# Routing weights of a mixture of experts: two fp32r terms, held twice and spread in the two row halves of the array, instead of three bf16 terms

## The chip, the cores and the metric

The kernel runs on all eight NeuronCores of one Trainium2 chip. Each core computes one element of a batch of eight; the weights are the same for all and there is no exchange between cores. The metric is the device time of the slowest core in microseconds (us); lower is better. A core has five engines that run side by side and wait for each other through semaphores: TensorE (PE: it loads a stationary operand, "PEld" in the profile, and streams a moving one past it), VectorE (DVE), ScalarE (ACT), GpSimd (POOL) and SyncE (SP), which here only issues DMAs.

## The reference

Two decoder layers on `x` (8 x 128 x 128): linear attention, cross attention, a mixture of experts, retention, a second cross attention and a ternary feed-forward layer, each added to `x`. The change lies in the mixture of experts:

```python
def _L0_ffn_ref(hidden_states, Wr, br, Wg_s, bg_s, Wu_s, bu_s, Wd_s, bd_s, Wg, bg, Wu, bu, Wd, bd):
    H, I, E, K = (128, 64, 32, 8)
    ...
    aff = jax.nn.sigmoid(jnp.dot(x.astype(jnp.float32), Wr) + br)
    top_v, top_i = jax.lax.top_k(aff, K)
    top_w = top_v / (jnp.sum(top_v, axis=-1, keepdims=True) + 1e-09)
    w_full = w_full.at[jnp.arange(T)[:, None], top_i].set(top_w)
    shared = jnp.dot(silu(jnp.dot(x, Wg_s) + bg_s) * (jnp.dot(x, Wu_s) + bu_s), Wd_s) + bd_s
    gate = silu(jnp.einsum('th,ehi->eti', x, Wg) + bg[:, None, :])
    up = jnp.einsum('th,ehi->eti', x, Wu) + bu[:, None, :]
    down = jnp.einsum('eti,eih->eth', gate * up, Wd) + bd[:, None, :]
    routed = jnp.einsum('te,eth->th', w_full, down)
```

There are 32 experts of width 64 and 128 tokens on each core. Every expert is computed for every token; `w_full` holds each token's eight weights and zeros elsewhere.

## The kernel before

It is one hand-written program per engine; within an engine the instructions run in the order of the text, and the semaphores are set and awaited by hand. Operands of all stages lie in SBUF at once, and all weights are loaded by a list of DMAs that SP issues at the start.

The experts stage holds everything transposed: partitions are the inner units (two experts of 64, a pair, fill 128), and the free dimension is the 128 tokens. The 16 pairs make four quads (`j` = 0 to 3); `j` = 4 (`QUADS`) is the shared expert, 64 units wide. For each quad:

- PE, `hidden("wg", j)` and `hidden("wu", j)` (from line 589): four 128x128 fp32 products each into one PSUM bank (1 and 2 in turn for gate, 3 and 4 for up). An fp32 product is two load-and-multiply instructions, an fp32r or bf16 product one.
- ACT, `silus(j)` (line 1201): SiLU of the gate, one instruction per pair.
- DVE, `hidden(j, ...)` (L930): up plus bias, times SiLU, one instruction per pair, into `hid`.
- PE, `spread(j)` (L602): the routing weight of each pair's experts is copied onto the 64 partitions of each expert, by multiplying a 0/1 matrix `sel` (stationary) with the transposed weights `w_T` (moving). Four products of 128 tokens fill one bank, 5 or 6.
- DVE, `weighted(j)` (L966): `hw = hid * spread`, one instruction of 128x512.
- PE, `experts_out(j)` (L614): four fp32 products of `hw` with the down weights, all added up in bank 7. The last quad's are written out at L648.

Ahead of the spreads, DVE finds the eight largest affinities and the weights (L943 to L964). Since `w_T` and `sel` are bf16, the weights are split in three bf16 terms, side by side in `w_3` (128 tokens x 96), between the instructions of `hidden(0, ...)`. PE turns `w_3` round with `ident_b` (96 x 128, bank 0), and ACT copies the result to `w_T` (bf16, L1214) and `w_f` (fp32, L1215). `w_f` is multiplied with the down bias, which lies three times under itself in 96 rows (L643); beside it stands the shared expert's product of 64 rows (L642). `sel` (96 rows x 2048) and `ident_b` are made by ACT in `repeater` (L1130, L1131), in the first cross attention.

The order on PE around the spreads is the text of lines 622 to 650: quads 0 to 2 of gate and up, the residual into bank 7, the turned weights, gate 3, spread 0 and 1, up 3, the shared gate and up, out 0, spread 2, out 1, spread 3, the shared output, the bias, out 2, out 3. On DVE it is `hidden(1)`, `hidden(2)`, `weighted(0)`, `weighted(1)`, `hidden(3)`, `hidden(QUADS)`, `weighted(2)`, `weighted(3)`.

Products whose operands lie in 64 partitions only are found elsewhere too. In the cross attentions, `halves` are the partitions 0 to 63 and 64 to 127; `guard` (L457, fp32r, moving 248 columns) and `scores` (L472 and L475, fp32) multiply in the two halves in turn, each into another bank.

Of the kernel before, what the change touches and what calls it, by code (L numbers as in the profile page):

```python
# [28 lines left out]
F32 = mybir.dt.float32  # L29
F32R = mybir.dt.float32r  # L30
BF16 = mybir.dt.bfloat16
U8 = mybir.dt.uint8
ACT = mybir.ActivationFunctionType
# [3 lines left out]
S, D = 128, 128  # L37
# [6 lines left out]
E, EI, TOPK = 32, 64, 8  # L44
EPAIRS = E // 2
QUADS = EPAIRS // 4
# [8 lines left out]
BANK = 512  # L55
# [15 lines left out]
LIN, NLIN = columns(("wk", D), ("wq", D), ("wv", D), ("block", 128), ("wo", D), ("experts", E))  # L71
# [7 lines left out]
DOWN, NDOWN = columns(("bd", D), ("wd_s", D), ("wd", EPAIRS * D))  # L79
# [47 lines left out]
def build_program():  # L127
# [13 lines left out]
    with ctx:  # L141
        def sb(name, shape, dt=F32):
            return ctx.enter_context(nc.sbuf_tensor(name, shape, dt))

        s = {name: ctx.enter_context(nc.semaphore(name)) for name in SIGNALS}
# [4 lines left out]
        con, lin, rows = sb("con_sb", [128, NCON]), sb("lin_sb", [128, NLIN]), sb("rows_sb", [128, NROWS])  # L150
        bias = sb("bias_sb", [128, NBIAS])
        xat0, moe, down = sb("xat0_sb", [128, NXAT0]), sb("moe_sb", [128, NMOE]), sb("down_sb", [128, NDOWN])
# [28 lines left out]
        ak, ak_r = sb("ak", [128, PAIRS[0], KEYS]), sb("ak_r", [128, PAIRS[0], KEYS], F32R)  # L181
        h_hi, h_lo = sb("h_hi_sb", [D, S], F32R)[:], sb("h_lo_sb", [D, S], F32R)[:]

        wv_hi, wv_lo = sb("wv_hi", [128, 2 * BANK], F32R), sb("wv_lo", [128, 2 * BANK], F32R)

        def layers(name, rows, heads, n):

# [14 lines left out]
        def cut(i, n=1):  # L202
            return arena[:, i * BANK:(i + n) * BANK]
# [2 lines left out]
        aff, rep, wn = (sb(n, [S, E]) for n in ("aff", "rep", "wn"))  # L206
        top, tsum = sb("top", [S, TOPK]), sb("tsum", [S, 3])

        w_rest, w_3, w_T = sb("w_rest", [S, E]), sb("w_3", [S, 3 * E], BF16), sb("w_T", [3 * E, S], BF16)
        w_f, sel, ident_b = sb("w_f", [3 * E, S]), sb("sel", [3 * E, E, EI], BF16), sb("ident_b", [128, 128], BF16)  # L210
        si, hid, hw = (cut(4 * i, 4).rearrange("p (j t) -> p j t", j=4) for i in range(3))
        si_s, hid_s = sb("si_s", [EI, S]), sb("hid_s", [EI, S])

# [2 lines left out]
        r_even, r_odd = ([cut(2 * n + i).rearrange("p (h t) -> p h t", h=4) for i in range(2)] for n in (3, 4))  # L216
        r_heads = (r_even, r_odd)
        SCORES = (2, 3, 5, 6)
        r_a, r_v = cut(10, 2), sb("r_v", [S, RH * D])
        gsum, gvar, gx, gsq, gln, grs = (sb(n, [S, w]) for n, w in (  # L220
            ("gsum", GROUPS), ("gvar", GROUPS), ("gx", D), ("gsq", D), ("gln", GROUPS), ("grs", GROUPS)))
# [12 lines left out]
        def bank(i, n=BANK, rows=slice(0, 128)):  # L234
            return psum[rows, i * BANK:i * BANK + n]

        def part(tile, table, name, i=0, n=None):
            lo, w = table[name]
            return tile[:, lo + i:lo + i + (w if n is None else n)]
# [15 lines left out]
        def each(t, n):  # L255

            return t.rearrange("p (k o) -> p k o", o=1).to_broadcast([t.shape[0], t.shape[1], n])

        ident = part(con, CON, "ident")
# [55 lines left out]
        def _(pe):  # L315
            mm, tr = nc.tensor.matmul, nc.tensor.transpose

            def one(out, w, m):

                return mm(out, w, m, start=True, stop=True)  # L320
# [57 lines left out]
            halves = [slice(HD * h, HD * h + HD) for h in range(2)]  # L378
# [190 lines left out]
            for b, name in ((3, "k"), (4, "ks")):  # L569
                for p in range(PAIRS[1]):  # L570
                    last = one(bank(b)[:, p * S2:(p + 1) * S2], part(xat1, XAT1, name, p * 128, 128), c1T[:])
# [17 lines left out]
            def hidden(name, j):  # L589

                b, done, used = ((1, "mo_gate", "mo_silu"), (3, "mo_up", "mo_h"))[name == "wu"]
                if j >= 2:
                    pe.wait_ge(s[used], 4 * (j - 1))
                if j < QUADS:
                    for i in range(4):
                        p = 4 * j + i
                        last = one(bank(b + j % 2)[:, i * S:(i + 1) * S], part(moe, MOE, name, p * 128, 128), hT[:])
                else:
                    last = one(bank(b + j % 2, S, slice(0, EI)), part(moe, MOE, name + "_s"), hT[:])
                last.then_inc(s[done], 1)  # L600

            def spread(j):  # L602

                if j == 0:
                    pe.wait_ge(s["mo_wt_out"], 1)
                if j >= 2:
                    pe.wait_ge(s["mo_hw"], j - 1)
                for i in range(4):
                    p = 4 * j + i
                    last = one(bank(5 + j % 2)[:, i * S:(i + 1) * S],  # L610
                               sel[:, 2 * p:2 * p + 2, :].rearrange("k e i -> k (e i)"), w_T[:])
                last.then_inc(s["mo_spread"], 1)

            def experts_out(j):  # L614
# [10 lines left out]
            pe.wait_ge(s["bias_ok"], 3)  # L625
            lay(bank(7, D), resb[2][:])
            pe.wait_ge(s["mo_w"], 1)
            one(bank(0, S, slice(0, 3 * E)), w_3[:], ident_b[:]).then_inc(s["mo_wt"], 1)
            hidden("wg", 3)
            spread(0)  # L630
            spread(1)
            hidden("wu", 3)
            hidden("wg", QUADS)
            hidden("wu", QUADS)
            experts_out(0)
            spread(2)
            experts_out(1)
            spread(3)

            pe.wait_ge(s["mo_wt_out"], 2)  # L640
            pe.wait_ge(s["mo_h"], 4 * QUADS + 1)
            mm(bank(7, D), hid_s[:], part(down, DOWN, "wd_s")[0:EI, :], start=False, stop=False, skip_group_check=True)  # L642
            mm(bank(7, D), w_f[:], part(down, DOWN, "bd")[0:3 * E, :], start=False, stop=False, skip_group_check=True)  # L643
            experts_out(2)
            pe.wait_ge(s["mo_hw"], QUADS)
            for i in range(4):
                j = QUADS - 1
                last = mm(bank(7, D), hw[:, j, i * S:(i + 1) * S], part(down, DOWN, "wd", (4 * j + i) * D, D),  # L648
                          start=False, stop=(i == 3), skip_group_check=True)
# [22 lines left out]
            for i, b in enumerate(SCORES):  # L672
# [3 lines left out]
                for p in range(2):  # L676
                    h = 2 * (i // 2) + p
# [4 lines left out]
            for i in range(len(SCORES)):  # L682
                pe.wait_ge(s["re_ad"], i + 1)
                for p in range(2):
                    h = 2 * (2 * (i // 2) + p) + i % 2
# [48 lines left out]
        def _(dve):  # L734
# [12 lines left out]
            def mul(out, a, b):  # L747
                return V.tensor_tensor(out, a, b, ALU.mult)  # L748
# [184 lines left out]
            def signal(ins):  # L933

                ins.then_inc(s["v_link"], 1)
                links[0] += 1
                return links[0]
# [15 lines left out]
            hidden(0, (1,))  # L953
            dve.wait_ge(s["v_link"], max(total, taken))
            share_ = (wn[:], tsum[:, 2:3])
            parts = [w_3[:, i * E:(i + 1) * E] for i in range(3)]
            first = signal(V.tensor_scalar(parts[0], *share_, None, ALU.mult))
            hidden(0, (2,))
            dve.wait_ge(s["v_link"], first)
            second = [signal(V.scalar_tensor_tensor(out=out, in0=share_[0], scalar=share_[1], in1=parts[0], op0=ALU.mult,  # L960
                                                    op1=ALU.subtract)) for out in (parts[1], w_rest[:])][-1]
            hidden(0, (3,))
            dve.wait_ge(s["v_link"], second)
            V.tensor_tensor(parts[2], w_rest[:], parts[1], ALU.subtract).then_inc(s["mo_w"], 1)  # L964

            def weighted(j):  # L966
                dve.wait_ge(s["mo_spread"], j + 1)
                dve.wait_ge(s["mo_h"], 4 * (j + 1))
                mul(hw[:, j, :], hid[:, j, :], bank(5 + j % 2)).then_inc(s["mo_hw"], 1)

            quad = range(4)
            hidden(1, quad)
# [105 lines left out]
        def _(act):  # L1078
# [48 lines left out]
            def repeater():  # L1127

                act.wait_ge(s["block_in"], 16)
                A(ident_b[:], ident, ACT.Copy)  # L1130
                A(sel[:], each(part(lin, LIN, "experts")[0:3 * E, :], EI), ACT.Copy).then_inc(s["sel_ok"], 1)  # L1131

            def absolutes():

# [76 lines left out]
            for j in range(3):  # L1211
                silus(j)
            act.wait_ge(s["mo_wt"], 1)
            A(w_T[:], bank(0, S, slice(0, 3 * E)), ACT.Copy).then_inc(s["mo_wt_out"], 1)  # L1214
            A(w_f[:], bank(0, S, slice(0, 3 * E)), ACT.Copy).then_inc(s["mo_wt_out"], 1)  # L1215
            silus(3)
            silus(QUADS)

# [115 lines left out]
def _constants():  # L1334
    f = np.float32
    i = np.arange(128)
    diff = i[:, None] - i[None, :]
    out = {"ident": np.eye(128, dtype=f), "experts": np.tile(np.eye(E, dtype=f), (3, 1)),
           "block": (i[:, None] // 8 == i[None, :] // 8).astype(f),
           "decay": np.where(diff >= 0, f(GAMMA) ** np.maximum(diff, 0).astype(f), 0).astype(f)}  # L1340

    inv = (1.0 / 10000.0 ** (np.arange(0, ROT, 2, dtype=f) / f(ROT))).astype(f)
    ang = (np.arange(S, dtype=f)[None, :] * np.tile(np.repeat(inv, 2), 2)[:, None]).astype(f)
    out["cosA"] = np.cos(ang)
    out["sinA"] = np.sin(ang) * np.where(i % 2 == 0, -1, 1)[:, None]

    ang = (np.arange(S2, dtype=f)[None, :] * np.tile(inv, 4)[:, None]).astype(f)
    out["cosX"] = np.cos(ang)
    out["sinX"] = np.sin(ang) * np.where(i % HD < HD // 2, -1, 1)[:, None]
    return out  # L1350


def _layout(a):
# [4 lines left out]
    def pack(table, n, **parts):  # L1358
        t = np.zeros((128, n), f)
        for name, w in parts.items():  # L1360
            lo, width = table[name]
            w = np.asarray(w).reshape(-1, width)
            t[0:w.shape[0], lo:lo + width] = w
        return t
# [9 lines left out]
    for name, key in (("bq", "L0_attn_bq"), ("g_x0", "L0_xattn_g_x"), ("b_x0", "L0_xattn_b_x"), ("g_l0", "L0_xattn_g_l"),  # L1374
# [17 lines left out]
        "moe": pack(MOE, NMOE, wr=a["L0_ffn_Wr"], wg_s=a["L0_ffn_Wg_s"], wu_s=a["L0_ffn_Wu_s"],  # L1392
                    wg=a["L0_ffn_Wg"].transpose(1, 0, 2).reshape(D, -1),
                    wu=a["L0_ffn_Wu"].transpose(1, 0, 2).reshape(D, -1)),
        "down": pack(DOWN, NDOWN, bd=np.concatenate([a["L0_ffn_bd"]] * 3), wd_s=a["L0_ffn_Wd_s"],
                     wd=a["L0_ffn_Wd"].reshape(EPAIRS, 128, D).transpose(1, 0, 2).reshape(128, -1)),
    }
    wk = a["L1_xattn_Wkv"][:, 0:512]
# [24 lines left out]
```

## Time and profile before

| what | value |
|---|---|
| median of 3 runs | 113.14 us (113.09 to 113.54) |
| the profiled execution, its own time | 112.77 us |
| its span on the slowest core (core 3), first to last instruction | 111.2 us |
| spans of the eight cores | 106.9 to 111.2 us |
| busy: PE, PEld, DVE, ACT, POOL | 98.3, 76.5, 53.9, 48.8, 29.2 us |
| share of the chain that ended last: PE, DMA, DVE | 64%, 9%, 8% |

The time lies 1.57 us over the span, for what goes on ahead of the first and behind the last instruction. The chain that ended last is followed back from the last instruction, at each step to what released it; a piece of it names an engine and a line. In the chain an instruction counts from the end of the one before it to its own end. The end of a multiply is modelled: it lies some 0.17 us after its last column has gone in. Most helpers of PE share line 320, so there the operands tell the operations apart.

### The profile page before, as it was taken

The page shows a single profiled execution, that of the slowest core. Times are in us where ns is not written, and L with a number is a line of the kernel's source. Part 1 is how long each engine was busy: PE and PEld are TensorE (multiplying, and loading weights), DVE is VectorE, ACT ScalarE, POOL GpSimd, SP SyncE. Part 2 cuts the span into 40 slices and gives each one's busy share as a digit, 9 for nine tenths or more (in the row PEclk, how much of TensorE's full clock was granted, in tenths as well). Part 3 has the DMA queues.
Part 4 walks back from the last instruction along what each step waited for, and adds up shares of the span by engine and source line. Part 5 has one row for each costly group of instructions (what it writes and reads, how often), then busy time and mean ns, then how long its engine had stood idle before and what let it go on. Part 6 is the DMA issues. An engine that isn't in the chain of part 4 may idle for free.

```text
span 111.2 us, 2208 instructions; the slowest of 8 cores (106.9 to 111.2 us)
## 1 busy us (share of the span) xinstructions
PE 98.3 (88%) x705; PEld 76.5 (69%) x705; DVE 53.9 (48%) x171; ACT 48.8 (44%) x103; POOL 29.2 (26%) x34
## 2 busy tenths in 40 slices
PE   4875684799999999998999998998999998979990
PEld 1364641697688989983999892993953775974480
DVE  3255076137676623162488724473655397132332
ACT  1305292134349664247976300089920343830080
POOL 0130064200000000027999405987302100001000
PEclk9999999769999999999999999999999999999999
DMA  1999999999999521000000000000000000000000
GB/s 55 145 235 200 287 360 356 323 321 293 339 321 310 226 86 44 0 0 6 0 0 3 0 0 0 6 3 0 0 0 0 0 6 0 0 0 9 0 0 24
DMA packets 2875, 11.01 MB, mean 99 GB/s; under 512 B 440, under 2 KB 1456, under 8 KB 2224
## 3 DMA queue, kind: packets, MB, share of 16 engines
q1 hardware_dynamic: 2720, 10.79, 32.3%
q8 instruction: 6, 0.10, 0.3%
q10 hardware_dynamic: 144, 0.09, 0.3%
q14 instruction: 5, 0.04, 0.1%
HBM read 10.81 MB, written 0.07 MB: 98 GB/s over the span
## 4 chain that ended last, share of the span: by engine, by line
PE 64%; DMA 9%; DVE 8%; issue 6%; SPq 4%; ACT 4%; POOL 1%; POOLq 1%; DVEq 0%; ACTq 0%
PE psum L320 32%; DMA mrow<-mask 9%; PE psum L507 5%; PE psum L505 4%; PE psum L486 3%; PE psum L619 3%; PE psum L526 3%; SPq L289 2%; PE psum L472 2%; SPq L285 2%; PE psum L475 2%; PE psum L686 2%; PE psum L457 2%; PE psum L340 1%; PE psum L518 1%
## 5 line engine op out<-in xcount | busy, mean ns | idle before, releaser
L320 PE MATMUL psum<-warm_b 128*128 128x512 bf16 (+1 forms) x70 | 18.9, 405 | 1.7 <-DVE warm_b L773 1.5
L1259 POOL TENSOR_TENSOR rstd<-ag,half_n 128x1 f32<-128x1 f32 x6 | 3.3, 554 | 40.4 <-DVE ag L758 36.2
L320 PEld LDWEIGHTS psum<-warm_b 128*128 128x128 bf16 x70 | 7.1, 106 | 8.9 <-issue 4.5
L507 PE MATMUL psum<-v_l,p_l 128*128 128x65 f32 x48 | 9.3, 275 | 0.0
L505 PE MATMUL psum<-v_c,p_c 120*128 120x65 f32 x48 | 8.9, 267 | 0.0
L1084 ACT ACT_TABLE_LOAD x6 | 7.7, 1283 | 2.5 <-DVE v L789 2.4
L320 PE MATMUL psum<-hT,moe_sb 128*128 128x128 f32 (+1 forms) x68 | 8.4, 278 | 0.0
L861 DVE TENSOR_REDUCE nmax<-psum 128x4 f32<-128x992 f32 x6 | 7.2, 1192 | 2.5 <-PE psum L457 2.4
L320 PE MATMUL psum<-hT,xat_sb 128*128 128x128 f32 x48 | 7.5, 327 | 0.8 <-DVE hT L896 0.8
L320 PEld LDWEIGHTS psum<-hT,xat_sb 128*128 128x128 f32 x48 | 7.1, 239 | 1.4 <-issue 1.4
L320 PEld LDWEIGHTS psum<-hT,moe_sb 128*128 128x128 f32 (+1 forms) x68 | 7.8, 189 | 0.1
L505 PEld LDWEIGHTS psum<-v_c,p_c 120*128 120x128 f32 x48 | 7.6, 191 | 0.4
L507 PEld LDWEIGHTS psum<-v_l,p_l 128*128 128x128 f32 x48 | 7.3, 191 | 0.0
L748 DVE TENSOR_TENSOR arena<-psum,rows_sb 128x512 f32<-128x512 f32 (+1 forms) x8 | 4.5, 558 | 4.1 <-PE psum L320 4.1
L1275 POOL TENSOR_TENSOR wv_lo<-xat_sb,wv_hi 128x512 fp32r<-128x512 f32 x3 | 3.8, 1269 | 9.1 <-ACT wv_hi L1110 9.1
L320 PEld LDWEIGHTS psum<-hT,ret_sb 128*128 128x128 f32 x48 | 5.4, 192 | 0.6 <-issue 0.6
L1229 ACT ACTIVATE arena<-psum 64x512 f32<-64x512 f32 x2 | 1.2, 594 | 10.5 <-PE psum L320 10.5
L320 PE MATMUL psum<-hT,ret_sb 128*128 128x128 f32 x48 | 5.6, 276 | 0.1
L930 DVE SCALAR_TENSOR_TENSOR arena<-psum,con_sb,arena 128x128 f32<-128x128 f32 x16 | 4.7, 342 | 1.9 <-ACT arena L1208 1.9
L879 DVE RECIPROCAL rsum<-psum 128x4 f32<-128x4 f32 (+1 forms) x8 | 1.4, 177 | 8.3 <-PE psum L507 8.3
L472 PE MATMUL psum<-aq,ak 64*120 64x128 f32 x48 | 5.2, 294 | 0.0
L852 DVE CAST ak_r<-psum 128x512 fp32r<-128x512 f32 (+1 forms) x4 | 2.2, 559 | 6.0 <-PE psum L320 5.9
(220 smaller groups left out, 203.8 us busy)
## 6 DMA issues: line engine op xcount, KB each, us to landing
xat_sb<-xat SPq DMA_DIRECT2D x4, 512.0 KB, 10.0
ret_sb<-ret SPq DMA_DIRECT2D x1, 2048.0 KB, 29.9
xat_sb<-xat SPq DMA_DIRECT2D x1, 1280.0 KB, 17.1
down_sb<-down SPq DMA_DIRECT2D x1, 1152.0 KB, 25.8
moe_sb<-moe SPq DMA_DIRECT2D x1, 1104.0 KB, 20.8
moe_sb<-moe SPq DMA_DIRECT2D x1, 1024.0 KB, 24.2
rows_sb<-rows SPq DMA_DIRECT2D x1, 632.0 KB, 13.4
ffn_sb<-ffn SPq DMA_DIRECT2D x1, 512.0 KB, 13.3
```

What stands on the lines that cost most here:

```text
L320: return mm(out, w, m, start=True, stop=True)
L472: mm(bank(b + h, rows=slice(0, S2))[:, i * S:(i + 1) * S], ak[half, p, 0:S2], aq[half, p, :], start=(i == 0), stop=False, skip_group_check ...
L486: last = mm(split(bank(b + h), 2), ones_r[:], wide(m[:, 2 * h * S:2 * (h + 1) * S], 2), start=False, stop=True, skip_group_check=True)
L505: mm(out, p_c[u % 2][:, at:at + S], v_c[a][:, 4 * u + j, :], start=(n == 0), stop=False, skip_group_check=True)
L507: last = mm(out, p_l[u % 2][:, at:at + S], v_l[a][:, 4 * u + j, :], start=False, stop=True, skip_group_check=True)
L526: last = mm(bank(2, D), o_t[:, p, :], part(w, table, "o", p * D, D), start=(a == 0 and p == 0), stop=(p == PAIRS[a] - 1), skip_group_check ...
L619: mm(bank(7, D), hw[:, j, i * S:(i + 1) * S], part(down, DOWN, "wd", (4 * j + i) * D, D), start=False, stop=False, skip_group_check=True)
L748: return V.tensor_tensor(out, a, b, ALU.mult)
L861: V.tensor_reduce(split(out, 2), src.rearrange("p b (h k) -> p b h k", h=2), AX_X, ALU.max, negate=True).then_inc(s["at_max"], 1)
L930: V.scalar_tensor_tensor(out=out, in0=up, scalar=b, in1=g, op0=ALU.add, op1=ALU.mult)\
L1084: A(warm[:, at:at + 1], ones_f[0:1, 0:1], func)
L1275: P.tensor_tensor(wv_lo[:, at], part(tile, table, "v", i * BANK, BANK), wv_hi[:, at].bitcast(F32), ALU.subtract).then_inc(s["wv_lo"], 1)
```

## The change

The weights are split in two terms of type fp32r instead of three of bf16. Both terms are written twice: `w_2` has 128 columns, (high, low, high, low) of 32 each, so that after the turn each half of 64 partitions holds high and low. `sel` is now 128 rows of fp32r and lies in the memory of `wv`, which the first cross attention no longer needs by then. A spread product multiplies 64 rows: of each pair of products one uses partitions 0 to 63 and the other 64 to 127, and they go to two banks. `spread(0)` is now the spreads of quads 0 and 1, `spread(1)` those of 2 and 3 (banks 0 and 2, so it also waits for the SiLU of quad 3); each signals once. In PE's order `spread(0)` stands behind up 3, `spread(1)` between out 0 and out 1. The bias product has 64 rows instead of 96.

```diff
-        w_rest, w_3, w_T = sb("w_rest", [S, E]), sb("w_3", [S, 3 * E], BF16), sb("w_T", [3 * E, S], BF16)
-        w_f, sel, ident_b = sb("w_f", [3 * E, S]), sb("sel", [3 * E, E, EI], BF16), sb("ident_b", [128, 128], BF16)
+        w_2, w_T, w_f = sb("w_2", [S, 4 * E], F32R), sb("w_T", [4 * E, S], F32R), sb("w_f", [2 * E, S])
+        sel, ident_r = wv[:].rearrange("p (e i) -> p e i", e=E), sb("ident_r", [128, 128], F32R)
...
+        SPREAD = (5, 6, 0, 2)
...
-            def spread(j):
-
-                if j == 0:
+            def spread(two):
+
+                if two:
+                    pe.wait_ge(s["mo_wt_out"], 2)
+                    pe.wait_ge(s["mo_silu"], 4 * QUADS)
+                else:
                     pe.wait_ge(s["mo_wt_out"], 1)
-                if j >= 2:
-                    pe.wait_ge(s["mo_hw"], j - 1)
                 for i in range(4):
-                    p = 4 * j + i
-                    last = one(bank(5 + j % 2)[:, i * S:(i + 1) * S],
-                               sel[:, 2 * p:2 * p + 2, :].rearrange("k e i -> k (e i)"), w_T[:])
+                    for h, half in enumerate(halves):
+                        j = 2 * two + h
+                        p = 4 * j + i
+                        last = one(bank(SPREAD[j])[:, i * S:(i + 1) * S],
+                                   sel[half, 2 * p:2 * p + 2, :].rearrange("k e i -> k (e i)"), w_T[half, :])
                 last.then_inc(s["mo_spread"], 1)
...
-            one(bank(0, S, slice(0, 3 * E)), w_3[:], ident_b[:]).then_inc(s["mo_wt"], 1)
+            one(bank(0, S), w_2[:], ident_r[:]).then_inc(s["mo_wt"], 1)
             hidden("wg", 3)
+            hidden("wu", 3)
             spread(0)
-            spread(1)
-            hidden("wu", 3)
             hidden("wg", QUADS)
             hidden("wu", QUADS)
             experts_out(0)
-            spread(2)
+            spread(1)
             experts_out(1)
-            spread(3)
...
-            mm(bank(7, D), w_f[:], part(down, DOWN, "bd")[0:3 * E, :], start=False, stop=False, skip_group_check=True)
+            mm(bank(7, D), w_f[:], part(down, DOWN, "bd")[0:2 * E, :], start=False, stop=False, skip_group_check=True)
...
-            parts = [w_3[:, i * E:(i + 1) * E] for i in range(3)]
-            first = signal(V.tensor_scalar(parts[0], *share_, None, ALU.mult))
+            high, low = (split(w_2[:], 2)[:, :, i * E:(i + 1) * E] for i in range(2))
+            first = signal(V.tensor_scalar(high, wide(share_[0], 2), share_[1], None, ALU.mult))
             hidden(0, (2,))
             dve.wait_ge(s["v_link"], first)
-            second = [signal(V.scalar_tensor_tensor(out=out, in0=share_[0], scalar=share_[1], in1=parts[0], op0=ALU.mult,
-                                                    op1=ALU.subtract)) for out in (parts[1], w_rest[:])][-1]
+            V.scalar_tensor_tensor(out=low, in0=wide(share_[0], 2), scalar=share_[1], in1=high.bitcast(F32), op0=ALU.mult,
+                                   op1=ALU.subtract).then_inc(s["mo_w"], 1)
             hidden(0, (3,))
-            dve.wait_ge(s["v_link"], second)
-            V.tensor_tensor(parts[2], w_rest[:], parts[1], ALU.subtract).then_inc(s["mo_w"], 1)
 
             def weighted(j):
-                dve.wait_ge(s["mo_spread"], j + 1)
+                dve.wait_ge(s["mo_spread"], j // 2 + 1)
                 dve.wait_ge(s["mo_h"], 4 * (j + 1))
-                mul(hw[:, j, :], hid[:, j, :], bank(5 + j % 2)).then_inc(s["mo_hw"], 1)
+                mul(hw[:, j, :], hid[:, j, :], bank(SPREAD[j])).then_inc(s["mo_hw"], 1)
...
-                A(ident_b[:], ident, ACT.Copy)
-                A(sel[:], each(part(lin, LIN, "experts")[0:3 * E, :], EI), ACT.Copy).then_inc(s["sel_ok"], 1)
+                A(ident_r[:], ident, ACT.Copy)
+                A(sel, each(part(lin, LIN, "experts"), EI), ACT.Copy).then_inc(s["sel_ok"], 1)
...
-            A(w_T[:], bank(0, S, slice(0, 3 * E)), ACT.Copy).then_inc(s["mo_wt_out"], 1)
-            A(w_f[:], bank(0, S, slice(0, 3 * E)), ACT.Copy).then_inc(s["mo_wt_out"], 1)
+            A(w_T[:], bank(0, S), ACT.Copy).then_inc(s["mo_wt_out"], 1)
+            A(w_f[:], bank(0, S, slice(0, 2 * E)), ACT.Copy).then_inc(s["mo_wt_out"], 1)
```

The DMAs keep their sizes; only the contents of two tables on the host change.

## Rows read from the trace of the kernel before

**Rows 1.** The page: the chain that ended last, by engine.
```profile
PE 64%; DMA 9%; DVE 8%; issue 6%; SPq 4%; ACT 4%; POOL 1%; POOLq 1%; DVEq 0%; ACTq 0%
```

**Rows 2.** The chain in the experts stage: start us, us, what ended.
```profile
52.35 0.14 issue
52.49 0.38 PE psum L334 x2
...
58.53 2.98 PE psum L320 x29
61.51 1.09 PE psum L619 x8
62.60 0.23 PE psum L320 x4
...
64.00 0.42 PE psum L642 x2
64.41 0.42 PE psum L643 x2
64.83 0.89 PE psum L619 x8
65.72 0.91 PE psum L648 x8
```

**Rows 3.** Timeline of DVE in that stage: start us, us, line, operation [idle before].
```profile
56.64 0.18 DVE L964 TENSOR_TENSOR w<-w_rest,w 128x32 bf16<-128x32 f32 x1
...
59.94 1.29 DVE L748 TENSOR_TENSOR arena<-arena,psum 128x512 f32<-128x512 f32 x2
61.14 1.12 DVE L930 SCALAR_TENSOR_TENSOR arena<-psum,con_sb,arena 128x128 f32<-128x128 f32 x4
62.17 0.33 DVE L930 SCALAR_TENSOR_TENSOR hid_s<-psum,con_sb,si_s 64x128 f32<-64x128 f32 x1
63.00 0.69 DVE L748 TENSOR_TENSOR arena<-arena,psum 128x512 f32<-128x512 f32 x1 [0.49 <-PE psum L320]
```

**Rows 4.** Timeline of PE there: start us, us, line, stationary*moving operands.
```profile
59.37 0.61 PE L320 MATMUL psum<-w_T,sel 96*128 96x128 bf16 x8
...
61.44 1.16 PE L619 MATMUL psum<-down_sb,arena 128*128 128x128 f32 x8
62.44 0.39 PE L320 MATMUL psum<-w_T,sel 96*128 96x128 bf16 x4
```

**Rows 5.** The chain where the first cross attention uses row halves.
```profile
29.57 0.42 PE psum L457 x4
29.99 0.66 PE psum L486 x2
30.65 0.41 PE psum L472 x4
31.07 0.22 PE psum L475 x4
```

**Rows 6.** Timeline of PEld there: four loads of row halves, fp32r.
```profile
29.50 0.30 PEld L457 LDWEIGHTS psum<-ak_r,aq_r 64*128 64x128 f32 x4 [0.20 <-issue]
```

**Rows 7.** Loads by operand: ns least/median/most, first and last start.
```profile
L320 PEld LDWEIGHTS psum<-w_T,sel x16: 95/98/100, 59.3 to 63.7; 96*128 96x128 bf16 x16
```

**Rows 8.** Timeline of ACT: making `sel`, what follows it, and the SiLU of gate 3.
```profile
34.49 1.90 ACT L1131 ACTIVATE sel<-lin_sb 96x2048 bf16<-96x2048 f32 x1
37.44 0.69 ACT L1160 ACTIVATE p_c<-psum,mcol 120x512 f32<-120x512 f32 x1 [1.04 <-PE psum L486]
...
59.63 1.15 ACT L1208 ACTIVATE arena<-psum,con_sb 128x128 f32<-128x128 f32 x4 [0.51 <-PE psum L320]
```

**Rows 9.** Groups of ACT by shape: total us, mean ns | idle before.
```profile
L1148 ACT ACTIVATE aq_r<-psum 128x512 fp32r<-128x512 f32 x2 | 1.2, 598 | 3.4 <-PE psum L320 3.4
L1149 ACT ACTIVATE aq<-psum 128x512 f32<-128x512 f32 x2 | 1.2, 593 | 0.0
```

**Rows 10.** Timeline of POOL: what the next stage asks of it.
```profile
67.47 0.57 POOL L1259 TENSOR_TENSOR rstd<-ag,half_n 128x1 f32<-128x1 f32 x1 [4.93 <-DVE ag L758]
```

More of the change, by code:

```diff
@@ L182, in build_program @@
         h_hi, h_lo = sb("h_hi_sb", [D, S], F32R)[:], sb("h_lo_sb", [D, S], F32R)[:]
-        wv_hi, wv_lo = sb("wv_hi", [128, 2 * BANK], F32R), sb("wv_lo", [128, 2 * BANK], F32R)
+        wv = sb("wv", [128, 4 * BANK], F32R)
+        wv_hi, wv_lo = wv[:, 0:2 * BANK], wv[:, 2 * BANK:4 * BANK]
         def layers(name, rows, heads, n):
@@ L1337, in _constants @@
     diff = i[:, None] - i[None, :]
-    out = {"ident": np.eye(128, dtype=f), "experts": np.tile(np.eye(E, dtype=f), (3, 1)),
+    out = {"ident": np.eye(128, dtype=f), "experts": np.tile(np.eye(E, dtype=f), (4, 1)),
            "block": (i[:, None] // 8 == i[None, :] // 8).astype(f),
@@ L1394, in _layout @@
                     wu=a["L0_ffn_Wu"].transpose(1, 0, 2).reshape(D, -1)),
-        "down": pack(DOWN, NDOWN, bd=np.concatenate([a["L0_ffn_bd"]] * 3), wd_s=a["L0_ffn_Wd_s"],
+        "down": pack(DOWN, NDOWN, bd=np.concatenate([a["L0_ffn_bd"]] * 2), wd_s=a["L0_ffn_Wd_s"],
                      wd=a["L0_ffn_Wd"].reshape(EPAIRS, 128, D).transpose(1, 0, 2).reshape(128, -1)),
```

## Prediction

> **What bounds the kernel now.** I read the page first, then the chain of the experts stage, then the timelines of each engine there, and last a stage that already multiplies in row halves. On the page PE carries 64% of the chain, eight times what DVE does [rows 1]. In the experts stage it carries all of it: from 52.49 to 66.63 us every piece of the chain is a PE instruction, and each begins where the last ended [rows 2]. So whatever adds to PE's sequence there is added to the stage, and what shortens DVE or ACT alone is worth nothing. The reader is to see three prices in the chain. Eight fp32 instructions cost 0.89 us, 0.11 each. A spread of four bf16 products costs 0.23 (one row stands for two) [rows 2]. And some pieces are 0.20 dearer than their instructions: the two of L642 (64 rows) take 0.42 instead of 0.22, the two of L643 behind them (96 rows) again 0.42, and the eight of L619 behind the shared expert (64 output columns) 1.09 instead of 0.89 [rows 2]. So PE pays about 0.20 when it passes between an operand of the full array and one of 64 rows or columns; 96 rows count as full, since the spreads between full operands show no such surplus. The cross attention shows the same price: four instructions of L472 take 0.41 behind a full product where the next four in row halves take 0.22 [rows 5].
>
> DVE is not late. Its first two weighted products start at 59.94 and take 1.29 together, so they are done at 61.23, before PE begins out 0 at 61.44 [rows 3, 4].
>
> **The change part by part.** All times are on core 3, in the time of the chain.
>
> DVE's splitting. Two of the four small instructions go, the last of them 0.18 long, and the other two grow from 32 columns to 64 [rows 3]. The split is done at 56.64 + 0.18 = 56.82 now, and PE comes to the turn at 58.53 [rows 2, 3]. Whatever is gained lies in a slack of 1.7, worth 0; growth would have to eat all of that to cost anything. The turn itself is one product, as before.
>
> ACT. `sel` and the identity become fp32r. An fp32r result costs ACT what an fp32 one does, 598 against 593 ns [rows 9], and `sel` keeps its 2048 columns per partition, so 1.90 stays. If it grew, 1.04 us of waiting behind it would cover it [rows 8]; only beyond that would it reach the attention. `w_T` is copied ahead of the SiLU of gate 3, which starts at 59.63 [rows 8], so it is there before its new first use at 60.4. Both 0.
>
> Spread 0. Today 29 products between 58.53 and 61.51 hold the turn, gate 3, eight bf16 products, up 3 and the shared gate and up [rows 2]. With up 3 drawn ahead, it ends at 58.53 + 0.06 (turn) + 0.05 (the first fp32 load behind it) + 16 x 0.111 = 60.42. Then comes a switch to row halves, 0.20, and four pairs. The nearest row for a pair is L457, fp32r in row halves: two pairs and a switch take 0.42 [rows 5], so 0.11 a pair, and the four loads begin as two pairs 0.11 apart (0.30 for all, less 0.19 for one) [rows 5, 6]. There 248 columns stream in a pair, here 128: the streaming halves, but the load doesn't. A load of fp32r in 64 rows takes about twice one of `sel` in bf16, 98 ns [rows 6, 7]. I take 0.11 for a pair, the load's pace. The ends are 0.055, the pace of one bf16 product today, and 0.22 if the halves took turns. The block costs 0.20 + 4 x 0.11 - 0.05 (the last pair streams half as long) = 0.58 and ends at 61.00. Today's eight bf16 products are done by 59.98 (59.37 + 0.61) [rows 4].
>
> The new wait. This is where the change bites. DVE's `weighted(0)` needs that block, and out 0 on PE needs `weighted(0)`. Today a weighted product starts 0.17 after its spread's end (62.83 to 63.00) and takes 0.69 [rows 3, 4]; a multiply starts 0.14 after the DVE instruction it waits for [rows 2]. So DVE runs from 61.17 to 61.86, and out 0 starts at 62.00 and, taking 1.16 from start to end [rows 4], ends at 63.16 instead of 62.60: **+0.56**. PE fills part of the time with the shared gate and up (0.20 + 4 x 0.11, to 61.64) and then stands. The switches around those are covered by this wait, whatever they cost. Queued behind the waiting DVE instruction are `weighted(1)`, `hidden(3)` and the shared expert's. By today's spacings [rows 3] they end 1.29, and 1.20 + 1.36 = 2.56, after 61.17, that is at 62.46 and 63.73.
>
> Behind it. Today out 0's end to the end of the stage takes 66.63 - 62.60 = 4.03 [rows 2]. Anew: spread block 0.58, out 1 with a switch 1.09, L642 with a switch 0.42, L643 without one 0.22 (64 rows now, like L642), out 2 with a switch 1.09, out 3 0.91: 4.31, **+0.28**. The switch that L643 loses returns at out 2; the two blocks of bf16 with the loads behind them become one with two switches. No wait is added here: L642 starts past 64.8 and its input is there at 63.73; out 2 starts at 65.5 and `weighted(2)`, released by the second block (63.74), ends at 63.91 + 0.69 = 64.60; `weighted(3)` ends 0.60 later, out 3 starts at 66.6. The block's wait for the last SiLU quad is over too: 59.63 + 1.15 = 60.78 [rows 8].
>
> After the stage all goes on from its end. POOL has been idle for 4.93 us when it is asked for the next root [rows 10], so nothing absorbs the delay.
>
> **Sum:** 0.56 + 0.28 = +0.84. The profiled execution took 112.77, so it would take 113.61; it lies 0.37 under the median of 113.14, and I carry that over: **113.98 us**, 0.7% slower.
>
> **The rivals.** First, pairs at the pace of one bf16 product, 0.055. Each block is shorter by 3 x 0.055 = 0.16, twice on the path: +0.52, 113.66. For it: streaming 128 columns is shorter than 248. Against: loads 0.11 apart in each half [rows 6]. The Trainium skill, TensorEngine Tiling, section Overview, says that contractions of at most 64 rows gain up to twice; in full on the bf16 pace that is this rival, and no row here shows it for fp32r with 128 columns.
>
> Second, the one on the other side: a free half loads ahead, under the stream before it, so neither switch nor load shows, and a block costs its streaming, 4 x 0.055 = 0.22 (half of L457's 0.11, for about half its columns). Then spread 0 ends at 60.64, DVE at 61.50, out 0 at 62.80 (+0.20); behind it 0.22 + 0.89 + 0.42 + 0.22 + 1.09 + 0.91 = 3.75 (-0.28): -0.08, 113.06, not slower. It decides once some 0.84 of the 0.94 of exposed switches (3 x 0.20) and loads (2 x 0.17) is hidden. For it: loads of two halves do overlap [rows 6]. Against: every change in the trace pays its 0.20, in both directions [rows 2, 5]. The Trainium skill has a rule for each: TensorE: Matmul & The Clock Gate, Part 3, lets a load run ahead where its row group is another; TensorEngine Tiling, Key Properties, says that a change of tiling mode drains the engine. The 0.20 of these rows speaks for the second.
>
> Third, the change doesn't do what it says: the halves take turns, since both signal through one sequence. A block is 8 x 0.11, 0.45 longer, twice: +1.74, 114.88. Against: four L457 instructions take only 0.22 beyond the switch [rows 5].
>
> **How the numbers follow.** Forecast 70%, first rival 12%, second 8%, third 7%, else 3%. About 0.5% (0.57 us) is what a measurement here can tell from no change. The three runs spread by 0.45, and the release times may be off by 0.1 each, so the forecast reaches from some 113.5 to 114.4; with the first rival's low end that makes 113.4 to 114.5. Slower by over 0.5%: 88% of the forecast, the third and under half of the first, 74%. Within: the rest of these and most of the second, 23%. Faster: 3%.
>
> **What would show it.** On DVE: `weighted(0)` near 61.2 with idle time before it, ended by PE. In the chain: a DVE piece of about 0.69 ahead of out 0, and two 0.20 surpluses around the second spread. In PE's rows: pairs of spread products that start together, 0.11 apart. A weighted product still by 60 us, or a chain through this stage of PE alone, would prove the wait wrong; spread pieces near 0.2 or 1.1 would prove the block's price wrong.

## The result and the profile after

The changed kernel takes 114.1 us, median of 20 runs, against 113.2 for the kernel before in as many: a ratio of 1.0094 (95% interval 1.0063 to 1.0124), that is +1.06 us (+0.71 to +1.40). It is slower by more than 0.5%. The prediction was 113.98.

| | before | after |
|---|---|---|
| profiled execution's own time, us | 112.77 | 113.05 |
| span on its slowest core | 111.2 (core 3) | 111.5 (core 2) |
| experts stage, from the first routing multiply's start to the last multiply's end | 14.13 | 15.09 |
| out 0's first start to that end | 5.18 | 5.43 |
| behind the stage to the end of the span | 44.6 | 44.4 |

The spans are no measure here: what lies ahead of the experts stage takes 49.5 to 52.0 us on the eight cores of the same profile, where the chain waits for DMAs. The stage itself is the same on all eight cores to 0.01 us, so the experiments are read by it. Some timed runs, and most of those of the experiments, fell in a slower state of the chip: the medians above count them, the ratios leave them out, so that several experiments have none, and the profiles are read on cores whose stretches it left alone.

PE's share of the whole chain is 68% (it answers to [rows 1]):

```profile
PE 68%; DVE 8%; DMA 7%; issue 6%; ACT 4%; SPq 2%; POOL 1%; POOLq 1%; DVEq 0%; ACTq 0%
```

The chain in the experts stage after, on core 2; it answers to [rows 2]. Line numbers have moved by a few from kernel to kernel; L322 is the old L320, L624 is out 0 to 2.

```profile
51.98 0.38 PE psum L336 x2
...
58.02 2.51 PE psum L322 x25
...
60.70 0.70 DVE arena L751
61.40 0.24 issue
61.64 1.13 PE psum L624 x8
62.77 0.59 PE psum L322 x8
63.36 1.09 PE psum L624 x8
64.45 0.42 PE psum L645 x2
64.87 0.22 PE psum L646 x2
65.09 1.09 PE psum L624 x8
66.18 0.91 PE psum L651 x8
```

A DVE piece of 0.70 now stands in a chain that was PE's alone, and it and the pauses beside it are the way from the first spread block (its end: 60.53) to out 0. The second block takes 0.59 and makes out 1 cost 1.09 instead of 0.95; this is out 1 in the chain before:

```profile
62.82 0.95 PE psum L619 x8
```

L646 has lost its switch (0.22 instead of 0.42), and the first eight of L624 behind it have got it (1.09 instead of 0.89).

PE's timeline (it answers to [rows 4]), the first block's loads in PEld's ([rows 6]), and the loads of the new operands by operand ([rows 7]):

```profile
59.85 0.67 PE L322 MATMUL psum<-w_T,wv 64*128 64x128 f32 x8
60.45 0.65 PE L322 MATMUL psum<-hT,moe_sb 128*64 128x128 f32 x4
61.64 1.13 PE L624 MATMUL psum<-down_sb,arena 128*128 128x128 f32 x8 [0.54 <-DVE arena L751]
```

```profile
59.85 0.52 PEld L322 LDWEIGHTS psum<-w_T,wv 64*128 64x128 f32 x8
```

The same timeline in the window from 59.80 to 59.90 alone:

```profile
59.85 0.19 PEld L322 LDWEIGHTS psum<-w_T,wv 64*128 64x128 f32 x2
```

```profile
L322 PEld LDWEIGHTS psum<-w_T,wv x16: 182/188/188, 59.9 to 63.0; 64*128 64x128 f32 x16
```

PE stands idle for 0.54 us ahead of out 0, and what ends it is DVE's weighted product. A load of `sel` takes 188 ns where it took 98. Two loads begin together at 59.85, and all eight within 0.52 - 0.19 = 0.33 us, that is as four pairs 0.11 apart.

DVE's timeline (it answers to [rows 3]):

```profile
55.56 0.27 DVE L963 SCALAR_TENSOR_TENSOR w<-wn,tsum,w 128x64 fp32r<-128x64 f32 x1
...
60.70 1.28 DVE L751 TENSOR_TENSOR arena<-arena,psum 128x512 f32<-128x512 f32 x2 [1.38 <-PE psum L322]
```

DVE is idle for 1.38 us ahead of its first weighted product, ended by PE's spread; before, that product followed the one ahead of it without a pause.

### The profile page after: what moved, and what is told of

Its sections match the earlier page's. It is cut to its first block, busy times and chain, and to the rows that moved or that the text cites. A ratio compares the mean times of both kernels' runs of the same rounds, so it can differ in the third digit from the quotient of the medians.

```text
span 111.5 us, 2205 instructions; the slowest of 8 cores (109.0 to 111.5 us)
## 1 busy us (share of the span) xinstructions
PE 97.7 (88%) x705; PEld 76.0 (68%) x705; DVE 53.3 (48%) x169; ACT 48.8 (44%) x103; POOL 29.2 (26%) x34
## 3 DMA queue, kind: packets, MB, share of 16 engines
q1 hardware_dynamic: 2720, 10.79, 32.0%
## 4 chain that ended last, share of the span: by engine, by line
PE 68%; DVE 8%; DMA 7%; issue 6%; ACT 4%; SPq 2%; POOL 1%; POOLq 1%; DVEq 0%; ACTq 0%
PE psum L322 36%; DMA xat_sb<-xat 7%; PE psum L509 5%; PE psum L507 5%; PE psum L488 3%; PE psum L624 3%; PE psum L474 2%; PE psum L528 2%; PE psum L477 2%; PE psum L689 2%; PE psum L459 2%; PE psum L342 1%; PE psum L520 1%; DVE diag L751 1%; PE psum L348 1%
## 5 line engine op out<-in xcount | busy, mean ns | idle before, releaser
L322 PE MATMUL psum<-warm_b 128*128 128x512 bf16 (+1 forms) x70 | 18.4, 397 | 1.9 <-DVE warm_b L776 1.5
L322 PEld LDWEIGHTS psum<-warm_b 128*128 128x128 bf16 x70 | 6.9, 103 | 9.0 <-issue 4.7
L322 PE MATMUL psum<-hT,moe_sb 128*128 128x128 f32 (+1 forms) x68 | 8.3, 278 | 0.0
L322 PEld LDWEIGHTS psum<-hT,moe_sb 128*128 128x128 f32 (+1 forms) x68 | 7.7, 189 | 0.1
L322 PE MATMUL psum<-hT,xat_sb 128*128 128x128 f32 x48 | 5.8, 278 | 0.8 <-DVE hT L899 0.8
L322 PEld LDWEIGHTS psum<-hT,xat_sb 128*128 128x128 f32 x48 | 5.5, 192 | 1.4 <-issue 1.4
L322 PE MATMUL psum<-c0T,xat_sb 128*128 128x120 f32 x16 | 3.9, 428 | 2.9 <-DMA xat_sb<-xat 2.9
L1276 POOL TENSOR_TENSOR wv<-xat_sb,wv 128x512 fp32r<-128x512 f32 x3 | 3.8, 1273 | 9.7 <-ACT wv L1111 9.7
L322 PEld LDWEIGHTS psum<-hT,ret_sb 128*128 128x128 f32 x48 | 5.4, 192 | 0.6 <-issue 0.6
L322 PE MATMUL psum<-hT,ret_sb 128*128 128x128 f32 x48 | 5.6, 277 | 0.1
L322 PEld LDWEIGHTS psum<-c0T,xat_sb 128*128 128x128 f32 x16 | 3.6, 331 | 3.0 <-issue 3.0
## 6 DMA issues: line engine op xcount, KB each, us to landing
down_sb<-down SPq DMA_DIRECT2D x1, 1152.0 KB, 23.8
```

The source lines that it names most:

```text
L1276: P.tensor_tensor(wv_lo[:, at], part(tile, table, "v", i * BANK, BANK), wv_hi[:, at].bitcast(F32), ALU.subtract).then_inc(s["wv_lo"], 1)
```

## The experiments

The theory: two things cost the time. The first block now ends so late that out 0 waits for DVE, and each block is fenced in by switches between row halves and the full array (the passages whose price the prediction read from the rows before), while a pair of fp32r products costs its load. Of the rivals, one says that there is no wait that counts and PE's own sequence is the whole price; one that it is the operands and not the order; one that halves or switches are priced otherwise. In the expectations the stage is the stretch of the table above.

**The first block back ahead of up 3.**

```diff
-            hidden("wu", 3)
             spread(0)
+            hidden("wu", 3)
             hidden("wg", QUADS)
```

> The changed kernel, but the first spread block stands ahead of up 3 again, as in the kernel before. Theory (out 0 waits for DVE, whose first weighted product waits for the late block): the wait goes, the chain through the stage is PE alone, and two switches and the loads stay: 0.33 before out 0 and 0.28 behind it, +0.6 us on the kernel before, some 0.35 less than the changed kernel. Rival (no wait counts, it is PE's own sequence of row halves): one more switch, +0.2 on the changed kernel, +1.1 to 1.3 on the kernel before.

The stage took 14.70 us: +0.57 on the kernel before, 0.39 less than the changed kernel; the ratio is 1.0075 (1.0019 to 1.0132). The chain, on core 1:

```profile
60.02 3.27 PE psum L322 x29
63.29 1.09 PE psum L624 x8
64.38 0.59 PE psum L322 x8
```

All of it is PE again, although PE has one more switch. So the wait is real and costs 0.39 net of that switch; 0.57 remains as the price of fp32r products in row halves, switches included.

**The new order with the old operands.**

```diff
             hidden("wg", 3)
-            spread(0)
-            spread(1)
             hidden("wu", 3)
+            spread(0)
...
             experts_out(0)
-            spread(2)
+            spread(1)
             experts_out(1)
-            spread(3)
```

with the blocks, banks and signals of the changed kernel, bf16, three terms, 96 rows.

> The kernel before with its three bf16 terms and 96 rows, but with the order, the banks and the two blocks of the changed kernel. Theory: the wait is one of the order alone, so it comes here too: the first block ends at 60.42 + 0.44 = 60.86, DVE runs from 61.03 to 61.73, out 0 begins some 0.24 later (a release of 0.14 to 0.24) and ends at 63.1 instead of 62.60: +0.5 us, and nothing behind it. Rival (the cost is that of fp32r and of the row halves): no change, within 0.1.

The stage took 14.65 us, +0.52. The chain, on core 7:

```profile
59.27 2.36 PE psum L321 x25
...
61.79 0.70 DVE arena L750
62.49 0.25 issue
62.73 1.13 PE psum L623 x8
63.86 0.45 PE psum L321 x8
64.31 0.95 PE psum L623 x8
```

The order alone brings the same DVE piece and the same wait. The block of eight bf16 products costs 0.45, without a switch on either side, and nothing is lost behind out 0. The rival that blames the operands alone would have had 14.13.

**Full rows in place of halves.**

```diff
...
-                                   sel[half, 2 * p:2 * p + 2, :].rearrange("k e i -> k (e i)"), w_T[half, :])
+                                   sel[:, 2 * p:2 * p + 2, :].rearrange("k e i -> k (e i)"), w_T[:])
...
-    "experts": np.tile(np.eye(E, dtype=f), (4, 1))
+    "experts": np.tile(np.eye(E, dtype=f), (2, 1))
```

> The changed kernel, but each spread product multiplies all 128 rows, with zeros in the lower half of the 0/1 matrix, so that nothing runs in halves and no switch stands around the blocks. Theory (an fp32r load of 128 columns sets 0.11, and halves run side by side): a block of eight costs 0.88 instead of 0.58; out 0 ends 0.9 later than in the kernel before, and 0.38 more comes behind it: +1.3 us, some 0.35 more than the changed kernel. Rival (an fp32r product of 128 columns costs 0.055 as a bf16 one does, and the switches are the whole price): +0.5 us, less than the changed kernel.

The stage took 15.44 us: +1.31 on the kernel before, 0.35 more than the changed kernel. The chain, on core 2:

```profile
58.15 2.76 PE psum L322 x25
...
62.02 1.13 PE psum L624 x8
63.15 0.84 PE psum L322 x8
63.99 0.94 PE psum L624 x8
```

Eight fp32r products cost 0.84, one every 0.105, instead of 0.45 in bf16, though they stream the same 128 columns. In halves two of them start every 0.11, so side by side they are about twice as fast. The changed kernel has 0.59 for the eight, the switch included; by the pace of the pairs, the last of which streams half as long, an estimated 0.39 of it is theirs. The switches (0.59 - 0.39 = 0.20 ahead, and 1.09 - 0.94 = 0.15 behind) give back most of that gain, and against bf16 nothing is gained at all. The Trainium skill says both: TensorEngine Tiling, section Overview, up to twice for at most 64 rows, and Key Properties, that a change of the mode drains the engine; the trace agrees with a pair in 0.11 against a single product in 0.105, and with a cost of 0.20 at the change, while no run here shows that this is a drain.

**The pace of a pair: two bf16 terms in the halves.** The weights keep fewer bits.

```diff
-        w_2, w_T, w_f = sb("w_2", [S, 4 * E], F32R), sb("w_T", [4 * E, S], F32R), sb("w_f", [2 * E, S])
-        sel, ident_r = wv[:].rearrange("p (e i) -> p e i", e=E), sb("ident_r", [128, 128], F32R)
+        w_2, w_T, w_f = sb("w_2", [S, 4 * E], BF16), sb("w_T", [4 * E, S], BF16), sb("w_f", [2 * E, S])
+        sel, ident_r = sb("sel", [128, E, EI], BF16)[:], sb("ident_r", [128, 128], BF16)
...
```

`sel` thus has memory of its own again.

> The changed kernel with two bf16 terms in place of the two fp32r ones (weights and 0/1 matrix both bf16; the weights keep fewer bits). Theory (a pair's price is its load, and a bf16 load takes half): pairs 0.055 apart and 0.05 less to load behind the switch, each block 0.37 to 0.42 instead of 0.59, so the stage falls from 15.09 by some 0.4 to 14.7 us. Rival (halves cost 0.11 a pair whatever the type): 15.09 stays.

The stage took 14.56 us, 0.53 less than the changed kernel; 0.4 was expected. The chain, on core 2:

```profile
59.59 2.24 PE psum L322 x25
...
62.00 0.70 DVE arena L751
...
64.08 0.33 PE psum L322 x8
```

The loads of `sel` in this run, those of the first block in time and all 16 by operand, and below them loads of 64 rows in fp32 in the kernel before (the shared expert's output):

```profile
61.42 0.23 PEld L322 LDWEIGHTS psum<-w_T,sel 64*128 64x128 bf16 x8
L322 PEld LDWEIGHTS psum<-w_T,sel x16: 92/94/96, 61.4 to 64.1; 64*128 64x128 bf16 x16
L642 PEld LDWEIGHTS psum<-down_sb,hid_s x2: 183/184/186, 63.9 to 64.0; 64*128 64x128 f32 x2
```

Each block is shorter by 0.26 to 0.27 (2.51 to 2.24, 0.59 to 0.33). The eight loads begin within 0.23 - 0.09 = 0.14 us instead of 0.33, so the steps between the pairs give 0.19 of that; the rest, 0.07 to 0.08, is near what the first load behind the switch is shorter by (94 ns instead of 188), where 0.05 was expected. So the halves' disadvantage against the old bf16 blocks (0.59 against 0.45) comes from the type. That it is the type's loads and not its streaming is argued: in [rows 5] a pair of 248 columns in fp32r takes the same 0.11 as one of 128 here. Even in bf16 the halves gain nothing, since the switch behind the block (1.09 instead of 0.95 for out 1) takes the rest: 0.33 + 1.09 = 1.42, against 0.45 + 0.95 = 1.40 in full rows. The Trainium skill, TensorE: Matmul & The Clock Gate, section Weight-path perf modes, says that loads of 128 columns are fast where the type is not FP32. The bf16 loads here agree (94 to 98 ns); fp32r loads at fp32's pace, 188 ns beside 184, and there the measurement decides.

**One wait less between DVE and out 0.**

```diff
                 pe.wait_ge(s["mo_hw"], j + 1)
-                if j == 0:
-                    pe.wait_ge(s["down_in"], 16)
...
+            pe.wait_ge(s["down_in"], 16)
             pe.wait_ge(s["mo_w"], 1)
```

> The changed kernel, but PE waits for the down weights' DMA ahead of the turn instead of between the wait for DVE's first weighted product and out 0. In the changed kernel out 0 begins 0.24 us after DVE's end, where 0.14 was reckoned; two waits stand one behind the other there. Theory (each wait takes PE's sequencer some 0.1 even if it is already met): the release falls to 0.14 and the experts stage from 15.09 to 14.99 us. Rival (a release into a product behind a switch takes longer): 15.09 stays.

The stage took 14.98 us, 0.11 less. The chain, on core 6:

```profile
61.94 0.70 DVE arena L750
62.63 0.14 issue
```

The release is 0.14 again. The second wait, for a DMA that in the changed kernel is issued at 14.0 us and lands 23.8 us later, is met long before that point, and still took its turn behind the first.

**No product 64 wide, in the kernel before.** The shared expert's gate and up multiply 128 columns (the 64 beside them are other weights, whose results meet rows of zeros), its output 128 rows.

```diff
-        si_s, hid_s = sb("si_s", [EI, S]), sb("hid_s", [EI, S])
+        si_s, hid_s = sb("si_s", [128, S]), sb("hid_s", [128, S])
...
-                    last = one(bank(b + j % 2, S, slice(0, EI)), part(moe, MOE, name + "_s"), hT[:])
+                    last = one(bank(b + j % 2, S), part(moe, MOE, name + "_s", 0, 128), hT[:])
...
-            mm(bank(7, D), hid_s[:], part(down, DOWN, "wd_s")[0:EI, :], start=False, stop=False, skip_group_check=True)
+            mm(bank(7, D), hid_s[:], part(down, DOWN, "wd_s"), start=False, stop=False, skip_group_check=True)
```

SiLU and the product with up run over all 128 partitions likewise.

> The kernel before, but the shared expert's gate, up and output use the full array (the weights beside it fill the 64 columns, rows of zeros the 64 rows), so that no product of the stage is 64 wide. Theory (each passage between a full operand and one of 64 rows or columns costs PE 0.20): four of them go, -0.8 us, and the stage's chain shows 0.89 for eight products and 0.22 for two everywhere. Rival (0.20 is the price of the small products themselves, or DVE is late as soon as PE is faster): 0 to -0.4 us, with a DVE piece in the stage's chain.

The stage took 13.46 us, 0.67 less than before, not 0.80; the ratio, 0.9947 (0.9876 to 1.0018), is unclear by itself. The chain, on core 5:

```profile
59.07 2.85 PE psum L320 x29
61.91 0.89 PE psum L619 x8
...
64.20 0.28 PE psum L642 x2
64.48 0.22 PE psum L643 x2
64.70 0.89 PE psum L619 x8
```

The chain is still PE's alone, and the 0.20 is not the price of the small products themselves: L643 (96 rows) and the L619 behind it multiply what they did before, and both became cheaper by 0.20.

Two of the four passages cost 0.20 and two cost 0.13 to 0.14: 2.98 became 2.85, and L642 0.28 instead of 0.42. L642 follows bf16 products here, and the first fp32 load shows by 0.06 behind those without any switch. So a passage costs 0.13 to 0.14 where the next load would have shown anyway (L642) or is a short one of 64 columns (the shared gate, in the 2.98), and 0.20 at the other two. That the difference is the next load fits these four cases and the remaining 0.07 of the bf16 halves; no run varied it by itself.

**Why the rest of the kernel became shorter.** The stretch behind the stage fell from 44.6 to 44.4 us. The chain late in the second cross attention of the kernel before has a pause of DVE that waits for nothing:

```profile
99.18 0.40 issue
99.58 0.30 DVE o_n L748
...
101.76 0.05 issue
```

In the changed kernel it is gone there (0.04), and some instructions later, at 101.82 and 101.97, DVE stands for 0.08 + 0.15 = 0.23 where the 0.05 at 101.76 stood before. So 0.36 goes and 0.18 comes:

```profile
99.66 0.04 issue
99.70 0.30 DVE o_n L751
...
101.82 0.08 issue
101.91 0.06 DVE res L1057
101.97 0.15 issue
```

The splitting has three DVE instructions fewer, one of them a wait. So three memsets were added at the start of DVE's program in the changed kernel:

```diff
             V.memset(epsc[:], EPS)
+            for i in range(3):
+                V.memset(spare[:, i:i + 1], 0.0)
```

> The changed kernel with three small memsets of an unused tile more at the start of DVE's program, which gives DVE as many instructions as in the kernel before. What comes behind the experts stage took 44.6 us before and 44.4 after; before, DVE stood for 0.40 instead of 0.04 us ahead of the last normalising product of the second cross attention. Theory (the pause lies at a fixed count of DVE's instructions, and three fewer moved it to where it hides in part): behind the stage 44.6 us again, with the pause ahead of the same product; the stage itself keeps 15.09. Rival (fp32r or the memory of the 0/1 matrix does it): 44.4 stays.

Behind the stage it took 44.6 us again, the stage kept 15.09, and on core 5 the pause stood ahead of the same product:

```profile
96.48 0.40 issue
96.87 0.30 DVE o_n L752
```

The profiles of the other runs fall in line, each on all the cores read. What lies behind the stage takes 44.5 to 44.7 us in the kernels with as many DVE instructions as before, the new order with the old operands among them, and 44.4 to 44.5 in those with three fewer, also in the one with bf16 halves and a `sel` in memory of its own. So the pause goes with the count of DVE's instructions, and neither fp32r nor the memory of `sel` brings it. What the chip does there no run shows; it was not tried further.

**Both gains together.** The kernel before, with the shared expert in full operands and the three memsets.

> The kernel before with the shared expert in full operands, and with the same three memsets more on DVE. Theory: the experts stage takes 13.46 us instead of 14.13 as in the run without the memsets; DVE's pause moves three instructions ahead, to a place where DVE waits for PE anyway, so that up to 0.35 us go behind the stage (44.6 to 44.25): together -0.7 to -1.0 us on the kernel before, a ratio of 0.991 to 0.994. Rival (nothing in DVE's count): -0.67 alone, 0.994. If PE's gain were lost later: 1.0.

The ratio is 0.9926 (0.9851 to 1.0001). The stage took 13.46 us, what lies behind it 44.2 to 44.3. The late chain, on core 7:

```profile
98.76 0.04 issue
...
100.99 0.05 issue
```

Neither pause is left in the chain. By the traces the kernel is 0.67 + 0.36 = 1.0 us faster than the kernel before.

> The kernel of the run before (shared expert in full operands, three memsets more on DVE), timed again beside the kernel before, since its interval reached 1.0. By the sum of the two stretches (13.46 instead of 14.13 us, 44.24 instead of 44.6) it should be 1.0 us faster, a ratio of 0.991; if the gain were only one of the traces, 1.0.

Again 13.46 and 44.3 us in its profile, on all eight cores; this repetition has no ratio of its own. So the stretches of two profiles have this version ahead of both kernels, while its measured time does not show it against the kernel before: that interval reaches just past 1.0.

## Why the prediction held, and where it did not

- **The new wait** was forecast as +0.56 up to out 0's end. Before, that end lies 10.11 us behind the stage's start (62.60 - 52.49), after, 10.79 (62.77 - 51.98): +0.68. The mechanism is the one forecast, as the run with the first block back ahead of up 3 shows. The term that was mis-sized is "a multiply starts 0.14 after the DVE instruction it waits for": here 0.24, since a second wait, long met, stands behind the first (both stand in the text of the kernel before too, where PE did not have to wait for DVE there); taking it away gave 0.11 back. The other terms of this stretch are off by 0.04 at most (block 2.51 from 58.02, where 2.47 was reckoned; out 0 1.13 for 1.16).
- **Behind it** +0.28 was forecast and +0.29 came: the pieces are 0.59, 1.09, 0.42, 0.22, 1.09 and 0.91, where 0.58, 1.09, 0.42, 0.22, 1.09 and 0.91 stood.
- **DVE's splitting, "worth 0"**: in the stage, yes; the split is done by 55.83 and PE needs it past 58. But three instructions fewer moved DVE's pause, 0.16 less behind the stage. The step that failed is that a gain in slack can have no effect elsewhere. The two misses nearly cancel, and that is luck: 0.96 - 0.16 = +0.80 in the traces, against 0.84. The interval of the timed runs, +0.71 to +1.40, holds both.
- **"0.20 at every passage"** holds for the rows that it came from and for the changed kernel (second block, out 1, L645, out 2). As a price of the passage alone it is too high: 0.13 to 0.20, probably by what the next load adds.
- **ACT's `sel`** kept its price, 1.91 us for 128 rows of fp32r ([rows 8] has 1.90):

```profile
34.00 1.91 ACT L1132 ACTIVATE wv<-lin_sb 128x2048 fp32r<-128x2048 f32 x1
```

- **The rivals.** Pairs at 0.055 fell: that pace comes with bf16 loads only. Free halves fell: the second block shows 0.59 where 0.22 would have stood, and the surplus behind it. Halves that take turns fell: their loads start in twos, and eight products with the switch take 0.59, where 0.84 without one is the price in full rows.

## What to carry to other kernels

When a step moves later in PE's order, follow its result out through the engine that uses it and back: here the way through DVE and back takes 0.17 + 0.70 + 0.24 us. It had been hidden under up 3 and the shared gate and up; with up 3 drawn ahead the shared products cover only half of it, and PE stands for 0.54. Before multiplying in row halves, count the passages: each costs 0.13 to 0.20 us here, and fp32r products in two halves side by side come no faster than bf16 products in full rows, two in 0.11 us. Padding the 64-wide products to the full array shortened the stage by 0.67 us, while no order of the spreads tried here shortened it.

## What was not expected of the hardware

- A wait that has long been met still took PE 0.11 us where it stood behind another one that is on the path (0.24 against 0.14).
- DVE pauses 0.40 us at a place that goes with the count of its instructions; three instructions more or fewer, far away, move the pause onto or off the chain, worth 0.16 to 0.36 us.
- fp32r loads 64 rows at fp32's pace: 188 ns (fp32 184), where the 0/1 matrix in bf16 takes 94.
